# Graph attention layer on one core: adjacency tiles 5 to 7 and the feed-forward weights asked for when the table is written, the later adjacency loads one per item, and a reordered tail

### What is the reference?

```python
mask = adj.astype(float32) + eye(2048)                 # adj: about 0.2% ones
q, k, v = (h @ W.T + b for W, b in ((Wq, bq), (Wk, bk), (Wv, bv)))   # 2048x256, 8 heads of 32
scores = einsum('nhd,mhd->hnm', q, k) / sqrt(32)
attn = softmax(where(mask == 0, -1e9, scores), axis=-1)
ctx = einsum('hnm,mhd->nhd', attn, v).reshape(2048, 256)
h1 = layer_norm(h + ctx @ Wo.T + bo, ln1_g, ln1_b)
ff = relu(h1 @ W1.T + b1) @ W2.T + b2                  # hidden width 1024
return layer_norm(h1 + ff, ln2_g, ln2_b)
```

### Which lines change?

- Loads: adjacency tile 5 is no longer asked for during the first stage. When the table is written, tiles 5 and 6, W1 (4 pieces), tile 7, W2 (4 pieces) and the second norm's rows are put in the queue with no other wait; before, tile 6 was asked for then, and W1, W2 and tiles 7 to 10 once the first gather was in. Tiles from 8 on are asked for one per item. The pieces signal two semaphores in turn.
- Scans inside the loop: one per item in items 0 to 7 and two in item 8 (before: two each in items 1 and 2, one in the others up to 7). The work on the long rows that follows the scans comes one item later in part, and its 16-tile comparison with column numbers moves from VectorE to ScalarE as squares and a ReLU.
- TensorE: ten 128x128 matmuls on ones ahead of the first; the row sums of x come from a 257th column of the query matmul in place of 32 one-column matmuls; the fold of b2 into b1 comes at item 1 and waits for W1 alone, and item 1's second layer waits for W2.
- The reciprocal roots of items 9 to 11 are computed on GpSimd in place of ScalarE and VectorE.
- Tail: ScalarE computes the long item's exponent before the ReLUs of item 15, and TensorE puts the long item's slot sum and projection between parts of item 15's second layer.

The diff, cut to its core:

```diff
@@ -42,10 +42,12 @@
 LONG = 16
-POOL_ROOTS = 8
+POOL_ROOTS = 11
+WARM = 10
 ITEMS = T + 1
-BEHIND = {0: (6,), 1: (7, 8), 2: (9, 10), 3: (11,), 4: (12,), 5: (13,), 6: (14,), 7: (15,)}
+BEHIND = {0: (6,), 1: (7,), 2: (8,), 3: (9,), 4: (10,), 5: (11,), 6: (12,), 7: (13,), 8: (14, 15)}
 SCANNED_BY = 8
+AHEAD = 8
 
...
@@ -156,6 +158,7 @@
         onehot = adj_ring[:, 1, 0:N // 2].bitcast(F16).rearrange("p (t n) -> p t n", t=T)
+        place_sq = adj_ring[:, 4, 0:N // 2].bitcast(BF16).rearrange("p (t n) -> p t n", t=T)
         long_gath = [adj_ring[:, 2 * a:2 * a + 2].rearrange("p r n -> p (r n)")[:, 0:SLOTS * 2 * D].bitcast(F32)
@@ -195,14 +198,15 @@
 
-        kv_weights_in = sem("kv_weights_in")
+        kv_weights_in = [sem(f"kv_weights_in{k}") for k in range(KD)]
         q_weights_in = sem("q_weights_in")
         kv_bias_in = sem("kv_bias_in")
         biases_in = sem("biases_in")
         wo_in = sem("wo_in")
-        ff_weights_in = sem("ff_weights_in")
+        w1_in = [sem(f"w1_in{c}") for c in range(2)]
+        w2_in = [sem(f"w2_in{c}") for c in range(2)]
         xt_in = [sem(f"xt_in{i}") for i in range(len(XT_GROUPS))]
-        adj_in = [sem(f"adj_in{i}") for i in range(ADJ_RING)]
+        adj_in = [[sem(f"adj_in{i}_{c}") for c in range(2)] for i in range(ADJ_RING)]
         table_written = [sem(f"table_written{i}") for i in range(TABLE_PARTS)]
...
@@ -341,7 +349,8 @@
             rows = w_kvq.rearrange("(k p) n -> p k n", p=P)
-            sp.dma_start(wkvq[:, :, 0:2 * D], rows[:, :, 0:2 * D]).then_inc(kv_weights_in, 16)
+            for k in range(KD):
+                sp.dma_start(wkvq[:, k, 0:2 * D], rows[:, k, 0:2 * D]).then_inc(kv_weights_in[k], 16)
 
@@ -350,7 +359,7 @@
                     cols = bass.ts(c, N // PIECES)
-                    sp.dma_start(adj_ring[:, r, cols], adj[bass.ts(t, P), cols]).then_inc(adj_in[r], 16)
+                    sp.dma_start(adj_ring[:, r, cols], adj[bass.ts(t, P), cols]).then_inc(adj_in[r][c % 2], 16)
 
@@ -381,24 +390,25 @@
             sp.dma_start(bias_blocks[:], bias_row[:, 3 * D:5 * D].rearrange("o (a p) -> (o a) p", p=P)).then_inc(wo_in, 16)
-            sp.dma_start(b1[:], b_1).then_inc(ff_weights_in, 16)
-            load_adj(5)
+            sp.dma_start(b1[:], b_1).then_inc(w1_in[0], 16)
             for r in range(TABLE_PARTS):
                 sp.wait_ge(table_written[r], 16 * T // TABLE_PARTS)
-            load_adj(EARLY)
-            sp.wait_ge(gathered[0], 16 * (NBRS - FIRST))
-            sp.dma_start(w1[:], w_1.rearrange("(k p) n -> p k n", p=P)).then_inc(ff_weights_in, 16)
-            sp.dma_start(w2[:], w_2.rearrange("(k p) n -> p k n", p=P)).then_inc(ff_weights_in, 16)
+            load_adj(5)
+            load_adj(6)
+            for c in range(4):
+                sp.dma_start(w1[:, c // 2, bass.ts(c % 2, FF // 2)],
+                             w_1.rearrange("(k p) n -> p k n", p=P)[:, c // 2, bass.ts(c % 2, FF // 2)]).then_inc(w1_in[c % 2], 16)
+            load_adj(7)
+            for c in range(4):
+                sp.dma_start(w2[:, bass.ts(c, FB // 4)],
+                             w_2.rearrange("(k p) n -> p k n", p=P)[:, bass.ts(c, FB // 4)]).then_inc(w2_in[c % 2], 16)
             for r in range(2):
-                sp.dma_start(ln2[:, r], ln_rows[2 + r:3 + r, :].to_broadcast([P, D])).then_inc(ff_weights_in, 16)
-            for t in range(EARLY + 1, EARLY + ADJ_RING):
-                load_adj(t)
+                sp.dma_start(ln2[:, r], ln_rows[2 + r:3 + r, :].to_broadcast([P, D])).then_inc(w2_in[r], 16)
             for j in range(ITEMS + 3):
-                for t in BEHIND.get(j, ()):
-                    if t + ADJ_RING < T:
-                        load_adj(t + ADJ_RING)
                 if GATH_RING + j < T:
                     load_self(GATH_RING + j)
+                if AHEAD + j < T:
+                    load_adj(AHEAD + j)
                 if 0 <= j - 3 < ITEMS:
@@ -425,11 +435,12 @@
             g = nc.gpsimd
+            g.memset(ones[:], 1.0).then_inc(ones_ready, 1)
             g.memset(b_raw, 0.0).then_inc(bias_zeroed, 1)
             g.memset(adj_ring[:, :, N:N + 8], 1).then_inc(pool_consts, 1)
             g.memset(needles[:], 1).then_inc(pool_consts, 1)
             g.memset(minus_half[:], -0.5).then_inc(pool_consts, 1)
-            g.memset(ones[:], 1.0).then_inc(pool_consts, 1)
+            g.memset(wkvq[:, :, 3 * D], -1.0 / D).then_inc(pool_consts, 1)
             g.memset(ones_bf[:], 1.0).then_inc(pool_consts, 1)
...
@@ -521,12 +533,10 @@
                     gather(t, range(FIRST, NBRS))
-                if j == LONG - 5:
+                if j == LONG - 4:
                     long_own()
-                elif j == LONG - 4:
-                    long_first(range(4))
                 elif j == LONG - 3:
-                    long_first(range(4, 8))
+                    long_first(range(SLOTS))
                 elif j == LONG - 2:
...
@@ -567,23 +578,24 @@
                 for k in range(KD):
+                    if t == 0:
+                        pe.wait_ge(kv_weights_in[k], 16)
                     last = mm(b, xt[:, t, k], wkvq[:, k, 0:2 * D], start=k == 0, stop=k == KD - 1)
                 last.then_inc(kv_product, 1)
             pe.wait_ge(q_weights_in, 16)
             pe.wait_ge(bias_step, 6)
             pe.wait_ge(pool_consts, 16)
             for t in range(T):
-                b = bank[t % 4][:, 0:D]
+                b = bank[t % 4][:, 0:D + 1]
                 if t >= 4:
                     pe.wait_ge(q_done, t - 3)
                 if t == T // 2:
                     pe.wait_ge(wo_in, 48)
                     pe.wait_ge(kv_staged, T)
                     tr(bank[FF2_BANK][:, 0:2 * KD], bias_blocks[:], eye[0:2 * KD, 0:2 * KD]).then_inc(biases_turned, 1)
-                bias(b, 0, True)
                 for k in range(KD):
-                    last = mm(b, xt[:, t, k], wkvq[:, k, 2 * D:3 * D], start=False, stop=k == KD - 1, skip_group_check=True)
-                last.then_inc(q_product, 1)
+                    mm(b, xt[:, t, k], wkvq[:, k, 2 * D:3 * D + 1], start=k == 0, stop=False, skip_group_check=True)
+                mm(b[:, 0:D], ones_bf[0:96, :], bias_parts[:, 0:D], start=False, stop=True, skip_group_check=True).then_inc(q_product, 1)
 
...
@@ -637,16 +649,18 @@
 
-            def second_layer(p):
+            def second_layer(p, first=0, end=FB):
                 dst = bank[FF2_BANK + p % 2][:, 0:D]
-                if p >= 2:
-                    pe.wait_ge(half2, p - 1)
-                add_turned(dst, h1_t)
-                for f in range(FB):
+                if first == 0:
+                    if p >= 2:
+                        pe.wait_ge(half2, p - 1)
+                    add_turned(dst, h1_t)
+                for f in range(first, end):
                     if f % 2 == 0:
                         pe.wait_ge(relu_done, 4 * p + f // 2 + 1)
                     last = mm(dst, hid[:, f], w2[:, f], start=False, stop=f == FB - 1, skip_group_check=True)
-                last.then_inc(ff2_done, 1)
+                if end == FB:
+                    last.then_inc(ff2_done, 1)
 
@@ -685,11 +699,10 @@
 
-            for t in range(T):
-                if t % (T // 2) == 0:
-                    pe.wait_ge(x_biased, 1 + t // (T // 2))
-                last = add_row_sum(bank[TURN_BANK + 2][:, t:t + 1], xt[:, t], True)
-            last.then_inc(x_summed, 1)
+            pe.wait_ge(bias_cols_ready, 1)
+            for k in range(KD):
+                last = mm(bank[FF1_BANK][:, 0:1], ones[:], bo_cols[:, k:k + 1], start=k == 0, stop=k == KD - 1)
+            last.then_inc(bo_summed, 1)
             pe.wait_ge(q_done, T)
@@ -697,11 +710,17 @@
                         first_layer(p - 1, a)
-                    second_layer(p - 1)
+                    second_layer(p - 1, 0, 4)
                     sum_slots(p)
+                    second_layer(p - 1, 4, 6)
                     project(p)
+                    second_layer(p - 1, 6, FB)
                     turn_norm(p)
                     continue
+                if p == 1:
+                    pe.wait_ge(w1_in[0], 48)
+                    pe.wait_ge(w1_in[1], 32)
+                    fold_b2()
                 if p < ITEMS:
@@ -709,8 +728,6 @@
                 if p == 0:
-                    pe.wait_ge(ff_weights_in, 80)
-                    fold_b2()
                     pe.wait_ge(wo_sums_ready, 1)
@@ -718,7 +735,7 @@
                     sum_places()
-                elif p == SCANNED_BY + 1:
+                elif p == SCANNED_BY + 2:
                     pick_lists()
@@ -729,10 +746,13 @@
                     first_layer(p - 1, 3)
+                    if p == 1:
+                        for c in range(2):
+                            pe.wait_ge(w2_in[c], 48)
                     second_layer(p - 1)
                 if p == SCANNED_BY:
                     pe.wait_ge(places_copied, 1)
-                elif p == SCANNED_BY + 1:
```

(82 more changed lines are left out.)

### What did one profiled run look like?

One profiled execution on the slowest core, in us unless ns is written; L12 is line 12 of the kernel. 1 busy time (PEld: TensorE's weight loads), 2 busy tenths in 40 slices (PEclk: granted clock), 3 DMA queues, 4 the chain that ended last, 5 costly groups with the idle time before them and its releaser, 6 DMA issues.

```text
span 292.7 us, 4776 instructions
## 1 busy us (share of the span) xinstructions
PE 256.4 (88%) x1548; PEld 220.8 (75%) x1548; DVE 226.4 (77%) x318; ACT 163.1 (56%) x474; POOL 151.0 (52%) x170
## 2 busy tenths in 40 slices
PE   1999999999598998988989999999679999958680
PEld 1444478999397897977979998999669999947570
DVE  0796927849899999999999999998999969380301
ACT  1052536631579788769676747756277577531341
POOL 6400027777675866766767766777777710000001
PEclk9999999755589999999999999999999999997686
DMA  7999965799998972543634634656555110000100
GB/s 230 342 399 407 370 236 194 254 361 375 384 355 294 315 222 74 159 129 88 175 108 119 182 92 121 173 172 216 162 137 150 43 32 20 1 0 20 37 2 16
DMA packets 31192, 52.45 MB, mean 179 GB/s; under 512 B 6905, under 2 KB 12797, under 8 KB 31051
## 3 DMA queue, kind: packets, MB, share of 16 engines
q1 hardware_dynamic: 17960, 27.54, 28.1%
q0 software_dynamic: 10480, 19.86, 22.7%
q10 hardware_dynamic: 2726, 4.73, 4.3%
HBM read 60.70 MB, written 6.42 MB: 229 GB/s over the span
## 4 chain that ended last, share of the span: by engine, by line
DVE 41%; PE 23%; issue 14%; DMA 11%; SPq 6%; ACT 3%; POOL 1%; POOLq 0%; DVEq 0%
PE psum L635 9%; DVE idx L1072 9%; DMA adj_ring<-in_adj_dram 9%; DVE sc L1154 8%; DVE prod L1143 8%; PE psum L648 6%; PE psum L617 5%; SPq L353 4%; DVE pv L1199 3%; PE psum L625 2%; DVE half L1208 1%; DVE outs L1234 1%; DVE gath L1065 1%; DMA gath<-kv_table,idx 1%; DVE psum L1190 1%
## 5 line engine op out<-in xcount | busy, mean ns | idle before, releaser
L457 POOL DMA_INDIRECT gath<-kv_table,idx x112 | 115.8, 1034 | 70.6 <-issue 55.5
L635 PE MATMUL psum<-h_t,w 128*128 128x128 f32 x544 | 70.1, 283 | 1.6 <-ACT h_t L935 1.6
L635 PEld LDWEIGHTS psum<-h_t,w 128*128 128x128 f32 x544 | 67.7, 199 | 3.0 <-ACT h_t L935 1.6
L648 PE MATMUL psum<-w,hid 128*128 128x256 f32 x272 | 61.8, 380 | 3.7 <-ACT hid L867 3.6
L648 PEld LDWEIGHTS psum<-w,hid 128*128 128x128 f32 x272 | 50.3, 190 | 10.4 <-ACT hid L867 4.2
L617 PE MATMUL psum<-eye,pv 128*128 128x128 f32 x288 | 39.0, 295 | 10.2 <-DVE pv L1199 10.2
L617 PEld LDWEIGHTS psum<-eye,pv 128*128 128x128 f32 x288 | 35.9, 154 | 12.7 <-issue 12.7
L867 ACT ACTIVATE hid<-psum,b_fold 128x128 f32<-128x128 f32 x136 | 38.7, 368 | 11.5 <-PE psum L635 11.1
L825 ACT ACTIVATE squares<-adj_ring,minus_half 128x2048 f16<-128x2048 int32 x16 | 32.0, 1997 | 23.1 <-DVE gath L1065 17.7
L1154 DVE TENSOR_REDUCE sc<-prod 128x64 f32<-128x2048 f32 x17 | 38.9, 2286 | 0.6
L1199 DVE TENSOR_TENSOR pv<-gath,psum 128x2048 f32<-128x2048 f32 x16 | 36.6, 2287 | 1.5
(11 more groups left out here) (142 smaller groups left out, 296.2 us busy)
## 6 DMA issues: line engine op xcount, KB each, us to landing
adj_ring<-in_adj_dram SPq DMA_DIRECT2D x64, 256.0 KB, 9.3
kv_table<-gath ACTq DMA_DIRECT2D x16, 256.0 KB, 5.6
gath<-kv_table SPq DMA_DIRECT2D x13, 256.0 KB, 3.0
w<-in_w_dram SPq DMA_DIRECT2D x2, 1024.0 KB, 7.2
out_dram<-outs SPq DMA_DIRECT2D x16, 128.0 KB, 2.9
gath<-kv_table,idx POOLq DMA_INDIRECT x112, 3.6
xt<-in_x_t_dram SPq DMA_DIRECT2D x3, 512.0 KB, 9.7
wkvq<-in_w_kvq_dram SPq DMA_DIRECT2D x1, 512.0 KB, 4.8
```

The costliest lines, as they stand in the source:

```text
L457: pool.indirect_dma_start(dst, None, table, bass.IndirectOffsetOnAxis(ap=ids, axis=0), bounds_check=N - 1, oob_is_err=False).then_inc(done ...
L635: last = mm(bank[FF1_BANK + f // HALF_FB][:, bass.ts(f % HALF_FB, P)], w1[:, k, bass.ts(f, P)], h1_t[:, k], start=f % HALF_FB == 0 and k = ...
L648: last = mm(dst, hid[:, f], w2[:, f], start=False, stop=f == FB - 1, skip_group_check=True)
```

### How fast was the old version?

| | before |
|---|---|
| median of 3 runs | 295.61 us (293.75 to 296.31) |
| profiled execution, its own time | 294.42 us |
| its span in the trace | 292.7 us |
| mean granted TensorE clock | 0.926 |
| PE busy | 256.4 us (88%) |
| DVE busy | 226.4 us (77%) |
| ACT busy | 163.1 us (56%) |
| POOL busy | 151.0 us (52%) |

### What happened to the run time?

Slower: a run takes 3.1% more time than it did.

| | before | after |
|---|---|---|
| median of the runs | 294.68 us (293.38 to 296.31) | 303.69 us (302.44 to 305.31) |
| ratio to before | | 1.031, 95% interval 1.023 to 1.039 |
| profiled execution, its own time | 294.42 us | 304.14 us |
| its span | 292.7 us | 302.3 us |
| mean granted TensorE clock | 0.926 | 0.900 |

A forecast was written before the change was run, and what follows sets the result against it. It took gathered rows, DMA and VectorE to bound the front, TensorE from about item 11, then a serial chain after item 15. Gains of 4 + 7.5 = 11.5 us gave 284 us, range 278 to 290.

The forecast's parts named there:

- The forecast's own terms for the first stage: Front and VectorE's work: 3 us from item 1's products, 0.9 from the tile wait, half of about 2; stated worth about 4 us.
- Item 1's products at 62.5 us in place of 65.66: Front: loads asked for at about 40 us use free bandwidth, so item 1's products start earlier, giving 3 us.
- The scans only move ... I count nothing for them: VectorE: scans move from items 1 and 2 to item 8 and beyond, where VectorE still bounds; counted as nothing.
- Of which ScalarE's extra work and TensorE's bound take half: The comparison leaving VectorE and the roots of items 9 to 11 give about 2 us, half of it lost.
- The tail: After item 15: exponent first, slot sum about 4 us earlier and shorter, 5.5 us, plus 2 us of first layer: 7.5 us.
- the 2 us for the first layer behind it: Tail: the long item's 6.67 us first layer runs at part clock, 3.84 us before for the same matmuls; 2 us counted.
- The way named to the other side: Bulk loads delay items 0 and 1 by 9 us, ScalarE's comparison holds item 10 for 5; 299 us; slower 0.02.

### Why was the prediction wrong?

It forecast 284 us (278 to 290), 4 us from the loads and VectorE's work and 7.5 us from the tail. Measured were 303.69 us, 9.0 us more than the kernel before. The main cause is that work was moved to places where another engine waits for it, in three spots. With the long rows' comparison put back on VectorE alone the kernel took 297.7 us (6.0 less), with the scans alone put back 299.55 us (4.1 less), with the fold of b2 alone put back to its old place 301.4 us (2.3 less by the median, 5.1 less by the fastest runs), and with the fold moved ahead of item 0's slot sum, a place that it had in neither kernel, 296.78 us (6.9 less). With the first three put back together it took 290.5 us, 13.2 less. The forecast's own terms for the first stage (3 us, 0.9 us and half of 2 us) add up to 4.9 us and not to 4.

- **"Item 1's products at 62.5 us in place of 65.66" fell.** They start at 66.18 us. The step was a sum of bytes over bandwidth for items 0 and 1 together, and it took the first stage's free bandwidth as free for all. The bulk loads move beside the first gathers: the rows of the fourth gather are there 8.46 us after its issue, before 2.55 us, and item 0's products start at 55.18 us, before 49.12. With tile 5 loaded early as before, they still waited 5.38 us for gathered rows, until 54.42. Item 1 does get its rows in time, but VectorE gets to it no sooner. Bandwidth wasn't the only limit on item 1's rows either: GpSimd issues the gathers one by one, about every 1.3 us, and is done with the last one at 59.88 us (before 60.38). By the Trainium skill, "DMA: Bandwidth & Descriptors", Queues, rings and completion order, each DMA engine takes turns between the queues for which it has work, packet by packet. The late gathers beside the bulk loads agree; no run here separates the queues or holds the bulk loads back alone, so that they are the reason is argued from the times.
- **The fold was not counted at all.** The fold of b2 into b1 is 16 one-column float32 matmuls (the trace shows two rows for each) and takes 6.8 to 7.0 us at the half clock (granted 0.50, 1.2 GHz). Before, it stood between the slot sum and the projection of item 0. The change puts it behind item 0's normalization, at 77.05 to 83.9 us, and VectorE waits 6.96 us for it. Put back to its old place alone, item 2 started only 1.2 us earlier, since there the fold delays the projection and, through ScalarE's order, item 1's exponent (a wait of 5.63 us). Ahead of the slot sum, in the 9.44 us for which TensorE waits, it cost almost nothing: item 2 started 7.4 us earlier. So in the changed kernel the fold cost most of its length at both places behind the slot sum of item 0. In the kernel before, VectorE did not wait for it at its old place: the slot sum came 3.3 us earlier, and VectorE had a second scan to do meanwhile.
- **"The scans only move ... I count nothing for them" fell.** With the old distribution alone the kernel took 299.55 us, 4.1 less. In item 1 VectorE has idle time to hide a scan of 2.29 us: with it the wait for the fold was 5.81 us in place of 6.96, and item 2 began 1.0 us later, which is about what two traces of the same code differ by there (0.8 us). In item 8 there is none: two scans and 1.02 us for tile 15, while TensorE waits 4.36 us and then takes 3.64 us for its slot sum in place of 1.91. The clock granted from 160 to 180 us fell from 1.00 to 0.83. The Trainium skill, "TensorE: Matmul & The Clock Gate", What's actually happening, says that the slow state is the default and that activity releases it. The trace agrees here, the half rate follows the wait; but a wait is not the only thing that it follows, since in the kernel before the clock fell from 1.00 to 0.50 at about 55 us while TensorE ran one-column matmuls without a pause.
- **"Of which ScalarE's extra work and TensorE's bound take half", that is 1 us: mis-sized.** The comparison costs ScalarE 4.78 us for 16 squares and 2.00 us for the ReLU where VectorE needs one pass of 2.29 us, and it stands in line ahead of the copy of the transposed rows, for which TensorE waits 3.56 us and then runs slower (1.68 us for the first quarter of the first layer in place of 1.06). With it back on VectorE the kernel took 297.7 us, 6.0 less, of which 5.35 us are there by item 11. That ScalarE was 56% busy said nothing about that moment. An estimate from the Trainium skill, "ScalarE: Activation LUTs", What ACT_TABLE_LOAD costs (280 ns + 0.833 ns per element with a pointer bias, 93 ns of it overlapped back to back), gives 16 x 294 ns = 4.7 us and 1.99 us for the ReLU, and the trace agrees with both.
- **The tail was right in its mechanism and too large.** Forecast 7.5 us, measured 15.0 - 9.6 = 5.4 us between item 15's slot sum and the end. The exponent comes first, the long slot sum starts 3.7 us earlier relative to item 15's (forecast 4), and takes 3.68 us in place of 5.35 (1.7). The mis-sized term is the 2 us for the first layer behind it: 6.43 us in place of 6.67, since TensorE still waits in the serial chain ahead of it (projection, statistics, roots, normalization), and the clock granted from 283 to 289 us is 0.50. With the three parts put back this layer took 5.39 us, so that this term changes by 1 us with the place at which the clock falls.
- **The way named to the other side came near by luck.** It gave 299 us, 9 us late at items 0 and 1 and 5 us for ScalarE's comparison, less the tail; with the tail's 7.5 us its own terms give 302 us. The 5 us were near the 6.0 measured. The 9 us were put on the loads, whose part is small: item 0 starts 6.06 us late, but with the three parts put back the slot sums of items 1 to 12 come only 1.8 to 2.9 us later than before. It named neither the fold nor the scans. What is left at the front isn't the first stage: GpSimd issues the first gather at 41.64 us in the changed kernel and at 41.77 us with the three parts put back, before at 41.47.

### What carries over to other kernels?

Work moved to an engine with a low average must be placed against that engine's queue at that moment: look up what stands behind it in program order and who waits for that. A move that keeps the amount of work can cost its full length if it leaves a stretch where its engine waits anyway for one where it sets the pace, or save it the other way round. Bandwidth that stands idle early is not free for bulk loads where small transfers on the path run in the same stretch: here the rows of the first gathers came 5.9 us later after their issue.

### What did the runs show of the hardware that was not expected?

- The 16 one-column float32 matmuls of the fold, with 128x128 weights, took 6.83 us at the half clock: the trace shows 32 rows of 0.21 us each. The first layer's 16 matmuls of 128 columns, 32 rows too, took 3.84 us at the full clock, 0.12 us a row, and four one-column rows took 0.50 us there, 0.125 us a row. So a column count of one saves nothing against 128, and the small-looking fold weighs more than half of an item's turn of some 11.5 us.
- A wait of 4.36 us of TensorE inside an otherwise full stretch was followed by matmuls at half speed (3.64 us in place of 1.91 for the slot sum), so that the stall cost 4.36 us and at least 1.73 us more.
- In the kernel before, TensorE's granted clock fell to 0.50 in the middle of 64 rows of one-column matmuls, 10.94 us without a pause, so that TensorE can lose its full clock without an idle time in the profile.
- On ScalarE one pass over 128x2048 elements took 2.00 us, but the same elements in 16 pieces, each with its own bias, 4.78 us.
